# Second cross-attention: one maximum over two score banks where they are neighbours, and another order of the first transfers

### What does this kernel compute?

```python
qm = _split_heads(q @ Wq.T + bq)
km = _split_heads(k @ Wk.T + bk)
vm = _split_heads(v @ Wv.T + bv)
scores = jnp.einsum('bnlh,bnph->bnlp', qm, km) / np.sqrt(HEAD_DIM).astype(np.float32)
mask = attention_mask[:, None, None, :]
scores = jnp.where(mask, scores, MASK_FILL)
attn = jax.nn.softmax(scores, axis=-1)
out = jnp.einsum('bnlp,bnph->bnlh', attn, vm)
...
return out @ Wo.T + bo
```

### Which lines change?

One reduction takes both banks of a pair where the second bank follows the first in memory, with one wait for both and one release of both. Where the pair wraps around from the last bank to the first, there are two, as before. On SyncE, the load of the second context goes behind all key transfers of the first batch, and the second batch's three parts are all stored before they are loaded.

```diff
             store_key(0, 0)
             load_key(0, 0)
             store_key(0, 1)
-            load(1)
-            load_key(0, 1)
             sp.wait_ge(fill_stored, 16)
             load_fill(0)
             store_key(0, 2)
+            load_key(0, 1)
             load_key(0, 2)
+            load(1)
             preset_values(0)
             preset_keys(1)
-            store_key(1, 0)
-            load_key(1, 0)
-            store_key(1, 1)
-            load_key(1, 1)
+            for i in range(3):
+                store_key(1, i)
             load_fill(1)
+            for i in range(3):
+                load_key(1, i)
             preset_values(1)
-            store_key(1, 2)
-            load_key(1, 2)
             load(2)
...
             def take_maxima(x, i):
-                for t in range(2):
-                    src = bank("max", x, i, t)
+                k = turn["max", x, i]
+                if k % BANKS == BANKS - 1:
+                    parts = [(slice(t, t + 1), ps_s[:, (k + t) % BANKS:(k + t) % BANKS + 1, :]) for t in range(2)]
+                else:
+                    parts = [(slice(0, 2), ps_s[:, k % BANKS:k % BANKS + 2, :])]
+                by_tile = tops[:, :, :].rearrange("p (t a) c -> p t a c", t=2)
+                for some, src in parts:
+                    dve.wait_ge(s_full, k + some.stop)
                     if i < 12:
                         a, piece = divmod(i, 3)
-                        dve.tensor_reduce(tops[:, PAIRS * t + a, piece:piece + 1], src[:, 0:PIECES[piece][1]], X, ALU.max).then_inc(s_free, 1)
+                        last = dve.tensor_reduce(by_tile[:, some, a, piece], src[:, :, 0:PIECES[piece][1]], X, ALU.max)
                     else:
-                        dve.tensor_reduce(tops[:, PAIRS * t:PAIRS * (t + 1), 3], src.rearrange("p (a n) -> p a n", a=PAIRS)[:, :, 0:PIECES[3][1]],
-                                          X, ALU.max).then_inc(s_free, 1)
+                        last = dve.tensor_reduce(by_tile[:, some, :, 3], src.rearrange("p t (a n) -> p t a n", a=PAIRS)[:, :, :, 0:PIECES[3][1]],
+                                                 X, ALU.max)
+                    last.then_inc(s_free, some.stop - some.start)
```

### Where does the old version spend its time?

The page is one execution under the profiler, slowest core; times in us unless marked ns, Lnnn a source line. Parts: engine busy times, 40 slices in busy tenths (PEclk is TensorE's granted clock), DMA queues, the critical chain, the costliest instruction groups (busy, mean ns, idle before and its releaser), DMA issues. The chain is left out here.

```text
span 1745.1 us, 49522 instructions
## 1 busy us (share of the span) xinstructions
PE 1402.2 (80%) x21115; PEld 934.1 (54%) x21115; DVE 1174.4 (67%) x2676; ACT 778.1 (45%) x1071; POOL 443.7 (25%) x219
## 2 busy tenths in 40 slices
PE   5888776987776459899989989999988998878537
PEld 3555454655544235556555555656555665544337
DVE  4555564666644558887888878888887888567513
ACT  2233212235433116656666656656666666610214
POOL 0001000004320505433244424433244423010044
PEclk9999896998769669999999999999999999988669
DMA  8797002000000877676677667676776767000285
GB/s 294 300 352 292 14 1 68 0 1 1 1 1 18 217 200 174 160 185 167 168 187 172 170 167 175 163 186 169 168 188 164 175 170 164 3 10 1 76 273 183
DMA packets 86997, 243.20 MB, mean 139 GB/s; under 512 B 11970, under 2 KB 32133, under 8 KB 86448
## 3 DMA queue, kind: packets, MB, share of 16 engines
q1 hardware_dynamic: 85296, 237.15, 49.7%
q0 software_dynamic: 1504, 3.17, 0.5%
HBM read 194.63 MB, written 46.11 MB: 138 GB/s over the span
## 5 line engine op out<-in xcount | busy, mean ns | idle before, releaser
L2402 ACT ACTIVATE xa_prob<-xa_ps_e,xa_zero 128x1024 f32<-128x1024 f32 (+1 forms) x416 | 458.4, 1113 | 329.1 <-PE xa_ps_e L2291 327.1
L2437 DVE TENSOR_REDUCE xa_tops<-xa_ps_s 128x1 f32<-128x512 f32 x768 | 486.8, 685 | 40.7 <-PE xa_ps_s L2244 37.2
L2178 POOL TENSOR_TENSOR xa_k_rest<-xa_kf,xa_k_part 128x1601 f32<-128x1601 f32 x32 | 103.4, 3230 | 466.8 <-ACT xa_k_part L2381 466.8
L2244 PE MATMUL xa_ps_s<-xa_keys,xa_qb_top 64*64 64x512 bf16 (+1 forms) x2048 | 171.5, 356 | 56.4 <-DVE xa_tops L2437 46.9
L2304 PE MATMUL xa_ps_o<-xa_prob,xa_vals 128*32 128x192 f32 (+1 forms) x3328 | 205.3, 333 | 3.0 <-ACT xa_prob L2402 1.6
L2291 PEld LDWEIGHTS xa_ps_e<-xa_qb,xa_keys 64*128 64x128 bf16 x6656 | 122.6, 96 | 129.7 <-issue 72.0
L2291 PE MATMUL xa_ps_e<-xa_qb,xa_keys 64*128 64x64 bf16 x6656 | 172.4, 192 | 12.9 <-DVE xa_qb L2457 8.4
L2223 PE MATMUL xa_ps_s<-xa_ctxT,xa_wkT 128*128 128x512 f32 (+1 forms) x256 | 126.9, 586 | 46.1 <-DMA xa_ctxT<-in_ctxT 31.2
L2423 DVE SCALAR_TENSOR_TENSOR xa_kf<-xa_ps_s,xa_bk,xa_mask_row 128x512 f32<-128x512 f32 (+1 forms) x128 | 80.8, 633 | 78.5 <-PE xa_ps_s L2223 77.8
L2229 PE MATMUL xa_ps_s<-xa_wvT,xa_ctxT 128*128 128x128 f32 (+1 forms) x832 | 127.7, 294 | 5.2 <-DVE xa_vals L2468 4.9
L2307 PE MATMUL xa_ps_o<-xa_prob,xa_vals 128*32 128x64 f32 (+1 forms) x3328 | 124.7, 219 | 2.0 <-issue 2.0
(11 more groups left out here) (352 smaller groups left out, 2158.4 us busy)
## 6 DMA issues: line engine op xcount, KB each, us to landing
xa_keys<-xa_keys_by_head SPq DMA_DIRECT2D x192, 400.2 KB
xa_keys_by_head<-xa_k_part SPq DMA_DIRECT2D x96, 400.2 KB, 7.7
xa_ctxT<-in_ctxT_by_chunk SPq DMA_DIRECT2D x16, 1601.0 KB, 9.7
xa_ctxT<-in_ctxT SPq DMA_DIRECT2D x32, 800.5 KB, 5.2
xa_ctx<-in_ctx SPq DMA_DIRECT2D x32, 768.0 KB
moe_weights<-in_L_ffn_w SPq DMA_DIRECT2D x23, 578.0 KB, 5.6
xa_mask_row<-in_mask_row SPq DMA_DIRECT2D x32, 200.1 KB, 5.3
xa_vals<-in_vals_row SPq DMA_DIRECT2D x2, 1664.0 KB, 8.9
```

What stands on the lines that cost most here:

```text
L2178: pool.tensor_tensor(k_rest[:, :], kf[:, :], k_part[0][:, :], ALU.subtract).then_inc(rest_ready, 1)
L2244: last = pe.matmul(ps_s[64 * u:64 * u + 64, (k + t) % BANKS, at:at + w], qb_top[x // 2 % 2][rows, 2 * a + u, now], keys[x % 3][rows, 2 * a ...
L2402: act.activation(prob[u % 3][0:r, :], flat(ps_e[0:r, k % 2, :, :]), ACT.Exp, bias=zero[0:r, 0:1], scale=SCALE).then_inc(e_free, 1)
L2437: dve.tensor_reduce(tops[:, PAIRS * t + a, piece:piece + 1], src[:, 0:PIECES[piece][1]], X, ALU.max).then_inc(s_free, 1)
```

### What were the times without the change?

| | |
|---|---|
| time, median of 3 runs (range) | 1755.7 us (1745.43 to 1758.68) |
| profiled execution: time, span | 1746.92 us, 1745.1 us |
| TensorE matmul busy | 1402.2 us (80%) |
| VectorE busy | 1174.4 us (67%) |
| ScalarE busy | 778.1 us (45%) |
| 900 to 1000 us, in the loop: TensorE, VectorE, ScalarE | 90.60, 84.09, 63.10 us |
| granted TensorE clock, 700 to 1000 us | 1.00 |

### What happened to the run time?

Run time went up by 2.4%.

The changed kernel took 1789.61 us in the median (1784.32 to 1800.73, 4 runs), the kernel before 1757.19 us in the same comparison: a ratio of 1.0244, 95% interval [1.0201, 1.0288]. The ratio is that of the fast executions and not that of the two medians, which lie 32 us (1.8%) apart. Its profiled execution, with a span of 1798.9 us, was the longest of its four.

What follows compares the result with a forecast made beforehand. TensorE was taken as nearly always at work in the second attention's loop, waiting for VectorE to free score banks. Terms +29, +3 and +1 us gave +33 on 1755.7, slightly less for the profiled run: 1786 us, range 1762 to 1806.

Steps and rivals of the forecast that it cites:

- a pair follows a pair 0.45 us later than before: Second attention's batch loop, neighbouring banks: both freed at the merged reduction's end, period 1.65 to 1.7 us instead of 1.20 to 1.24.
- this costs 1.05 us less 0.1 us in each batch: Batch loop: 3.5 successions x 2/3 with neighbouring banks x 0.45 us, less shorter reductions elsewhere; +29 us over 31 batches.
- The 0.1 us that shorter reductions were to give back: Batch loop, merged reductions elsewhere than in pair-after-pair stretches: perhaps 0.1 us saved per batch.
- the first 12 pairs lose 3 us: First 12 pairs, 17.05 us for 24 reductions: loss of 12 x 2/3 x 0.4 = 3 us.
- the transfers 1 us: Second context load delayed behind first batch's last store, wait for its keys shortened: -3 to +6 us, +1 likely.
- The strongest other side: If TensorE's waits follow VectorE's throughput alone: 0.1 us saved on 8.7 merged pairs a batch, -27 us, 1729 us.

### Why was the prediction right in its mechanism, and where its sizes were off?

**The main cause.** The kernel became slower by 2.44% [2.01%, 2.88%] (medians 1757.19 and 1789.61 us), because one reduction over two banks releases both only at its end. Three banks are shared, so the next pair of score banks needs one of the two that are being read. Before, TensorE filled the next pair while VectorE read the second half; now each waits for the other. With two reductions kept and only the release of the first bank moved to the end of the second, the kernel took 1796.92 us against 1744.98 us (ratio 1.0312 [1.0248, 1.0376]), and TensorE waited 93.3 us for the maxima instead of 46.9. With reductions merged only where no other pair comes next, it took 1748.42 us (1.0017 [0.9978, 1.0055]).

**The time came out closer than the loss.** The forecast was 1786 us, a sum of +33 us on 1755.7 us, and the median was 1789.61 us. But the loss was undersized: +33 us, and less by the time forecast, is 1.7 to 1.9%, and the ratio of 1.0244 is about 43 us. With the merged maxima alone and the transfers as before, the kernel took 1788.26 us against 1744.98 us, also 43 us. That the time was met to within 4 us is in part luck: the changed kernel's four executions span 16 us, and the 1755.7 us that the sum starts from lies above the medians of the kernel before in the later comparisons, 1744.98 and 1751.38 us. The undersized term is the loss of each batch.

**It was said that a pair follows a pair 0.45 us later than before.** The direction and the place were right; the step was undersized. Where TensorE comes straight back for banks, successive score matmuls stand 1.83 us apart after a merged pair, against 1.20 us: 0.63 us more. The estimate added 0.45 us from matmul to reduction and 1.2 us of reduction. The trace has 0.55 us (a merged reduction waits for both banks' scores), 1.23 us, and 0.05 us to the next matmul.

**It was said that this costs 1.05 us less 0.1 us in each batch.** It cost 1.35 us. The interval between two copies of the denominators on VectorE is one batch; over the first 28 its mean was 28.01 us before and 29.36 us after. In a stretch of six batches without any fall of the clock (1154.92 to 1328.63 us) it was 28.95 us after, where the undisturbed batches before took 28.00 and 27.17 us in turn: +1.37 us. The number of successions was right: by the kernel's bank numbers, 14 merged pairs in six batches are followed by a pair, 2.33 per batch. The step was too small. Where TensorE weighs values between the two pairs, the next scores came 1.35 us later before and 1.84 us later after, 0.49 us more. From 650 to 1480 us TensorE waited for the maxima 47 times for 1.1 us, as after a merged pair with no such work behind it, and 17 times for 0.4 us, as after one with it. A step of 0.63 us for the first and 0.49 us for the second is 0.59 us in the mean, and 2.33 of them are 1.38 us per batch (an estimate from these rows). The 0.1 us that shorter reductions were to give back isn't seen: the kernel with two thirds of the merging took 28.03 us per batch.

**What the sum left out.** The profiles differ by 48.1 us from the first of these copies to the last: 37.7 us in the first 28 intervals, and 10.4 us in the last three (63.6 to 74.0 us), for which the forecast took the loop's mean. Two things stand in those last batches. No keys or queries are prepared any more, so pairs follow each other more often (10 merged pairs followed by a pair in the last two sets of maxima, where the mean gives 4.7): TensorE waited 7.3 us for the maxima from 1510 to 1558 us, against 4.1 us in the like stretch before, from 1460 to 1508 us. And TensorE's granted clock was lower, 0.84 and 0.94 in the two batches that took 31.21 and 27.01 us instead of 23.90 us each; before it was 1.00. In these two its matmuls, the same in number, were busy for 46.8 us instead of 41.4 us. The forecast had no term for the clock. Over all the batches from first copy to last, the same number of matmuls were busy for 778.1 us instead of 763.9 us, so up to 14 of the 48 us are slower matmuls in this profile. More on this clock is told below. The profiled execution shows more of the loss than the others: its span grew by 53.8 us, the medians by 32 us.

**It was said that the first 12 pairs lose 3 us and the transfers 1 us.** The first twelve pairs lost 4.7 us (21.7 us instead of 17.0), and next to none of it is seen at the loop: the third batch's key projection waits for its context there (TensorE 13.77 us before, 7.82 us after), and VectorE's idle time before it fell from 15.16 to 9.21 us. The stretch ahead of the loop took 79.0 us after 78.6. The new order of the transfers alone gave 1745.96 us against 1744.98 us (1.0024 [0.9995, 1.0053]), which leaves room for the 1 us and for none.

**The strongest other side was VectorE's throughput: 0.1 us saved per merged pair.** VectorE did save, but less: 8 us of busy time in these reductions, 0.03 us for each of 253 merged pairs, and 3.3 us over all its work. One reduction of 1024 elements takes 1.23 us, and two of 512, which take 0.69 us each, overlap and take 1.29 us together. The saving is worth nothing here. With two thirds of the merging kept and no late release, VectorE's busy time for the maxima was 479.4 us instead of 486.8, and the time stayed the same. The Trainium skill ("VectorE: DVE Perf Modes", in the section on the TRN2 errata) gives (N+151)/0.96 ns for an fp32 `tensor_tensor` of N elements; an estimate from it is 1224 ns for 1024 and 691 ns for 512. This is another operation, but the reductions here agree, with 1226 and 685 ns. What two short ones cost above a long one is then 144 ns, and of that the overlap leaves 60.

### What carries over to other kernels?

Before two instructions on shared buffers are merged, count the buffers and find who waits for the first release: the merged one saves a start-up (0.06 us here), and takes away the half-pair of overlap (0.6 us here) wherever the producer needs one of those buffers next. Where the producer needs other buffers next, or none soon, merging did no harm here, and no good. And look at both engines' idle time of the pair of groups, not at the busy time: 50 us more on each side with less work on VectorE was the mark of two engines that had begun to take turns.

### What did the runs show of the hardware that was not expected?

TensorE's granted clock fell inside the loop when the waits grew. Over 660 to 1460 us it was 0.98 in the changed kernel, 0.98 with the merged maxima alone and 0.99 with the late release alone, and 1.00 in the other four profiles, the kernel before among them. Stretches of 4 us within one batch of the changed kernel (us, then busy time and instructions of TensorE matmul, its weight load, VectorE, ScalarE and GpSimd, granted clock, DMA share, GB/s):

```profile
898.00:902.00 4.00, 3.46 (x94) 2.27 (x92) 3.49 (x7) 2.23 (x3) 3.92 (x3) 1.00 0.97 202
902.00:906.00 4.00, 2.37 (x60) 1.42 (x60) 3.01 (x4) 2.12 (x2) 3.84 (x3) 1.00 0.94 273
906.00:910.00 4.00, 2.91 (x56) 1.62 (x52) 2.52 (x3) 1.12 (x1) 1.96 (x1) 0.62 0.40 101
910.00:914.00 4.00, 4.00 (x28) 1.58 (x24) 1.52 (x3) 1.11 (x1) 0.00 (x0) 0.53 1.04 193
914.00:918.00 4.00, 3.89 (x88) 1.99 (x86) 3.16 (x5) 1.38 (x2) 0.00 (x0) 1.00 0.14 26
```

Ahead of the first slow matmul (0.64 us at 907.57, where 0.41 us is usual) stand three waits of 1.09 us for the maxima, close together; from 902 to 906 us TensorE was busy for 2.37 of 4 us. Then it ran at the lower of its two levels, 1.2 GHz, for about 7 us, and the key projection that takes 1.12 us took 2.08 us:

```profile
902.55 0.41 PE L2242 MATMUL xa_ps_s<-xa_keys,xa_qb_top 64*64 64x512 bf16 x4 [1.09 <-DVE xa_tops L2441]
...
905.73 0.41 PE L2242 MATMUL xa_ps_s<-xa_keys,xa_qb_top 64*64 64x512 bf16 x4 [1.09 <-DVE xa_tops L2441]
...
907.57 0.64 PE L2242 MATMUL xa_ps_s<-xa_keys,xa_qb_top 64*64 64x512 bf16 x4 [1.09 <-DVE xa_tops L2441]
...
910.00 2.08 PE L2221 MATMUL xa_ps_s<-xa_ctxT,xa_wkT 128*128 128x512 f32 x2
...
916.17 1.12 PE L2221 MATMUL xa_ps_s<-xa_ctxT,xa_wkT 128*128 128x512 f32 x2
```

Whole batches show what this costs:

```profile
860.43:889.72 29.29, 25.97 (x534) 17.16 (x534) 23.31 (x42) 17.24 (x16) 6.46 (x2) 1.00 0.66 164
889.72:921.26 31.54, 27.13 (x522) 16.67 (x522) 22.75 (x40) 17.24 (x16) 14.47 (x6) 0.89 0.63 154
921.26:950.33 29.07, 25.94 (x534) 17.16 (x534) 23.24 (x40) 17.24 (x16) 6.46 (x2) 1.00 0.68 166
```

A batch with such a fall took 31.54 us, its neighbours 29.29 and 29.07. (The batches are of two kinds in turn, with 534 and 522 matmuls; others of its own kind, without a fall, took 28.30 to 29.11 us.) That the waits bring the fall is argued from their order and from the three kernels that have both; no run changed the clock alone. The waits are not the only way to it: in the kernel before, the granted clock was 0.83 from 1010 to 1020 us, with score matmuls of 0.64 us behind an idle time of 1.49 us that was no wait for the maxima. The Trainium skill ("TensorE: Matmul & The Clock Gate", in the section "A second HAM failure mode: psum-queue depth-cycling") tells of a kernel in which frequent short idles between groups of matmuls, as PSUM banks are cycled, make the clock swing between its two levels. The trace agrees, with 0.53 to 0.62 granted in the stretches from 906 to 914 us and no single idle time there above 1.1 us. If the waits do bring the fall, a late release is paid twice, once as the wait and once, in some batches, as slower matmuls.
